# Attention outputs by query with a denominator column, an inner-unit feed-forward and joint self scores in a one-core decoder layer

## The chip, the cores and the metric

The kernel runs on one core of a Trainium2 chip. The metric is device time in microseconds. PE is the matmul engine (TensorE), DVE the vector engine, ACT the scalar engine, POOL GpSimd, and SP issues loads.

## The reference

One decoder layer over 64 sequences (tiles) of 128 tokens, width 128, in float32:

```
x = x + SelfAttn(LN(x))      # 8 heads of 16, 2 key/value heads, window of 32 keys, one sink logit, scale 1/4
x = x + CrossAttn(LN(x), ctx) # 16 heads of 8, 120 context keys
x = x + MoE(LN(x))            # router: top 2 of 16 experts, sigmoid gates, expert width 128
        + Shared(LN(x))       # silu(x Wg) * (x Wu), inner width 256, then Wd
attn: e = exp(scores - m); out = (e @ v) / (e.sum() + exp(sink - m)); out @ Wo + bo
cross: out = softmax(q k / sqrt(8)) @ v; out @ wo + bo
```

## The kernel before, in words

The first and longest phase works through the 64 tiles in a software pipeline. `SKEW` says how many steps behind its tile each stage runs: ln1 -2, the self projections (`sproj`) -1, `self` and ln2 0, the cross projections (`xproj`) 1, `cross` 2, `xout` and ln3 3, `ffn` 4. One step thus holds one stage each of seven neighbouring tiles. `steps_of` writes steps -2 to 4 and 62 to 67 out and puts steps 5 to 61 into a hardware loop on each engine (57 iterations). The order inside a step is written out by hand for each engine, and engines wait for each other by semaphores. An engine takes its instructions strictly in that order. There are no double buffers for most tiles, so a producer also waits for the readers of the step before.

PE's order in a step: self scores (lines 373 and 375: a band mask matmul, then small matmuls for four query blocks, once for each of two key/value heads); first half of the cross scores (352); ln3 transpose (387); cross outputs (395: values as weights, so outputs stand feature by query, then a second set with `ones_x` gives the denominators, spread over the same rows); router (400); second half of the cross scores (352 again, into the banks of the self scores, so it waits for z_s); shared gate and up (406); transposes of z_s (411); cross values (415); transposes of normed rows and context (422, 423, 429); cross output projection (432, waits for `oT_x` of DVE); transposes of z_x, two groups (364); cross and self q and k (440 to 446); expert ranks (450, 451); self outputs (459), denominators from `esink` (461) and `ones_s` (464); transposes of `h_f` (470); third group of 364; self values (478); shared down (483, 484); self output projection (487, waits for `oT_s` of DVE); fourth group of 364.

ACT's order: xT_f (597), eight z_s (602), normed ln2 (587), esink (609), gates, th_f (616), e_s (619), xcT (625), xT_s (630), e_x 0 and 1 (591), q_s and four k_s (640, 642), hT_f (647), q_x and four k_x (652, 654), e_x 2 and 3, normed ln1 and ln3. DVE takes maxima and differences of the scores, reciprocals and products of the attention outputs (769, 773, 834, 841), top two experts, gated products, residual sums and layer norm statistics.

Matmuls in float32 run as two instructions, transposes as one. `tile_position` puts a matmul of few rows or columns into a part of the array.

After the tile loop come a routing table, the expert phase (pairs of 128-row blocks) and a final sum by gates.

## Time and profile before

| | before |
|---|---|
| median of 3 runs (lowest, highest) | 1212.65 us (1212.48, 1212.79) |
| profiled execution, first to last instruction | 1207.0 us |
| mean granted PE clock | 0.968 |

The profiled execution has no total of its own in the record. Its span leaves out what lies before the first and after the last instruction. The page gives each engine's busy time and instruction count; a row of the timeline is a run of equal instructions, with its start from the span's start, the time from the first's start to the last's end, and in brackets idle time ahead of it and what ended it. Starts of consecutive rows are the times to compare, since matmuls overlap. Rows of a sequencer ("PEldq") show the engine's control instructions, which aren't counted as busy.

### The profile page before, as it was taken

The numbers are of one execution on the slowest core, as the hardware profiler recorded it, in microseconds if no ns is written. First come the engines' busy times: TensorE is split into PE (matmuls) and PEld (weight loads), VectorE is DVE, ScalarE is ACT, GpSimd is POOL, SyncE is SP. The second block draws the span as 40 slices with busy tenths as digits, with TensorE's granted clock in tenths as the row PEclk, the third lists the DMA queues.
The fourth block names the chain that finished last, engine by engine and source line by source line (L and its number), as shares of the span: only waits on it lengthen the run. The fifth ranks groups of instructions, "written<-read, shape, count | busy, mean of one in ns | idle before, by whom it ended". The sixth has DMA issues, their size and how long they took to land.

```text
span 1207.0 us, 43962 instructions
## 1 busy us (share of the span) xinstructions
PE 1071.8 (89%) x13539; PEld 754.3 (62%) x13540; DVE 925.2 (77%) x2684; ACT 777.0 (64%) x2332; POOL 547.2 (45%) x1110
## 2 busy tenths in 40 slices
PE   4899999999999999999999999999998578888920
PEld 2567676676776766667676676776766356665610
DVE  2488888888888888888888888888888534444538
ACT  3677777777777777777777777777775234444410
POOL 1144444444444444444444444444443337777740
PEclk9999999999999999999999999999999779999975
DMA  4000000000000000000000000000001033333349
GB/s 163 10 15 20 19 17 17 22 17 17 17 21 17 17 19 19 17 17 19 19 17 17 21 17 17 17 21 17 15 16 50 27 93 104 105 105 104 103 139 318
DMA packets 69215, 55.17 MB, mean 46 GB/s; under 512 B 10432, under 2 KB 63424, under 8 KB 69184
## 3 DMA queue, kind: packets, MB, share of 16 engines
q1 hardware_dynamic: 50944, 31.58, 9.1%
q0 software_dynamic: 8704, 17.91, 4.3%
q10 hardware_dynamic: 9536, 5.30, 1.5%
q8 instruction: 16, 0.26, 0.1%
q14 instruction: 15, 0.12, 0.0%
HBM read 32.66 MB, written 24.20 MB: 47 GB/s over the span
## 4 chain that ended last, share of the span: by engine, by line
PE 54%; issue 16%; DVE 16%; DMA 3%; SPq 2%; DVEq 2%; ACT 1%; POOL 1%; POOLq 0%; ACTq 0%
PE PS L395 10%; PE PS L375 6%; PE PS L352 5%; DVE rden_x L769 5%; PE PS L364 5%; PE PS L532 4%; PE PS L478 3%; PE PS L459 2%; PE PS L483 2%; PE PS L461 2%; PE PS L470 2%; PE PS L400 2%; PE PS L464 2%; PE PS L554 2%; PE PS L373 2%
## 5 line engine op out<-in xcount | busy, mean ns | idle before, releaser
L962 POOL TENSOR_SCALAR var_ln<-mv_ln 128x1 f32<-128x1 f32 x192 | 36.3, 189 | 360.2 <-DVE mv_ln L731 355.9
L994 POOL DMA_INDIRECT sent_rows<-rows_sent,row_i x128 | 130.5, 1019 | 89.3 <-DVE row_i L847 65.2
L1008 POOL DMA_INDIRECT made_rows<-rows_out,rows_in x144 | 137.8, 957 | 66.5 <-issue 37.3
L746 DVE TENSOR_TENSOR z_x<-PS,max_x 128x960 f32<-128x960 f32 x128 | 147.7, 1154 | 8.2
L739 DVE TENSOR_REDUCE max_x<-PS 128x8 f32<-128x960 f32 x128 | 147.8, 1155 | 3.6 <-PE PS L352 3.4
L591 ACT ACTIVATE e_x<-PS 120x512 f32<-120x512 f32 x256 | 141.0, 613 | 8.9 <-PE PS L364 2.2
L364 PE MATMUL PS<-pack_first,z_x 128*120 128x128 f32 x1024 | 143.6, 273 | 0.0
L352 PE MATMUL PS<-k_x,q_x 32*128 32x480 f32 x512 | 139.3, 621 | 1.7 <-ACT z_s L602 1.0
L602 ACT ACTIVATE z_s<-PS,nmax_s 128x64 f32<-128x64 f32 x512 | 112.0, 337 | 14.3 <-DVE nmax_s L758 14.3
L965 POOL TENSOR_TENSOR rstd_ln<-var_ln,minus_half 128x1 f32<-128x1 f32 x192 | 106.3, 554 | 30.0 <-POOL var_ln L962 29.8
L364 PEld LDWEIGHTS PS<-pack_first,z_x 128*120 128x120 f32 x1024 | 117.7, 138 | 0.4 <-issue 0.4
L914 DVE SCALAR_TENSOR_TENSOR g_e<-th_e,PS 128x256 f32<-128x256 f32 x72 | 30.4, 422 | 93.7 <-ACT th_e L678 93.7
L587 ACT ACTIVATE xn_ln<-X,shift_ln,rstd_ln 128x128 f32 (+1 forms) x192 | 94.4, 540 | 6.9 <-POOL shift_ln L968 6.9
L642 ACT ACTIVATE k_s<-PS,bk_half,pack_first 128x128 f32<-128x128 f32 x256 | 95.9, 461 | 0.0
L654 ACT ACTIVATE k_x<-PS,bxk_half,pack_first 128x120 f32<-128x120 f32 x256 | 94.9, 466 | 0.0
L532 PE MATMUL PS<-w_up,xT_e 128*128 x288 | 83.5, 414 | 10.3 <-issue 5.3
L375 PE MATMUL PS<-k_s,q_s 64*32 64x256 f32 x1024 | 84.1, 400 | 0.0
L834 DVE RECIPROCAL rden_s<-PS 128x128 f32<-128x128 f32 x64 | 61.3, 958 | 24.5 <-PE PS L464 18.4
L406 PE MATMUL PS<-pack_third,xT_f 128*128 128x512 f32 x128 | 73.0, 652 | 0.5 <-DVE logit L765 0.5
L597 ACT COPY xT_f<-PS 128x128 f32<-128x128 f32 x64 | 17.0, 265 | 84.7 <-PE PS L387 84.7
L968 POOL TENSOR_SCALAR shift_ln<-mv_ln,rstd_ln 128x1 f32<-128x1 f32 x192 | 50.5, 263 | 41.3 <-POOL rstd_ln L965 41.1
L395 PE MATMUL PS<-e_x,v_x 120*32 120x128 f32 x2048 | 69.2, 276 | 0.0
(149 smaller groups left out, 2508.2 us busy)
## 6 DMA issues: line engine op xcount, KB each, us to landing
rows_in<-sent_rows SPq DMA_DIRECT2D x144, 64.5 KB
back<-made_rows SPq DMA_DIRECT2D x32, 256.0 KB, 5.2
X<-x SPq DMA_DIRECT2D x64, 64.0 KB, 1.7
out<-X ACTq DMA_DIRECT2D x32, 128.0 KB, 5.1
ctx_now<-ctx SPq DMA_DIRECT2D x64, 60.0 KB, 1.8
made_rows<-rows_out,rows_in POOLq DMA_INDIRECT x144, 2.3
w_up<-gate_up SPq DMA_DIRECT2D x1, 2048.0 KB, 7.9
sent_rows<-rows_sent,row_i POOLq DMA_INDIRECT x128, 2.4
```

Source lines behind the costliest of these rows:

```text
L352: mm = pe.matmul(SC[1 - half][:, b, 0:4 * SK], q_x[32 * g:32 * g + 32, :], k_x[32 * g:32 * g + 32, :, :].rearrange("p h k -> p (h k)"), st ...
L364: mm = pe.transpose(TR[c % 2][0:SK, j * P:(j + 1) * P], z_x[:, 4 * c + j, :], ident[:])
L375: mm = pe.matmul(scores[b:b + WIN], q_s[64 * kv:64 * kv + 64, b:b + WIN], k_s[64 * kv:64 * kv + 64, :, b:b + 2 * WIN], start=False, stop=T ...
L395: mm = pe.matmul(M0[32 * g:32 * g + 32, part * P:(part + 1) * P], of(g, hl), e_x[0:SK, 4 * g + hl, :], start=(hl == 0), stop=(hl == 3), ti ...
L532: mm = pe.matmul(GU[(u - 1) % 2][:, a * 2 * EH:(a + 1) * 2 * EH], xT_e[:, a, :], w_up[:].rearrange("p e n -> p (e n)")[:, bass.ds(expert_a ...
L591: nc.scalar.activation(e_x[0:SK, 4 * c:4 * c + 4, :], TR[c % 2][0:SK, :].rearrange("p (h q) -> p h q", q=P), ACT.Exp, scale=1.0 / XD ** 0. ...
L602: z = nc.scalar.activation(z_s[:, h, :], SC[0][:, h // 4, (h % 4) * 2 * WIN:(h % 4 + 1) * 2 * WIN], ACT.Identity, bias=nmax_s[:, h:h + 1])
L739: nc.vector.tensor_reduce(max_x[:, 8 * half:8 * half + 8], SC[1 - half][:, :, 0:4 * SK].rearrange("p b (h k) -> p b h k", k=SK), AX.X, ALU ...
L746: nc.vector.tensor_tensor(z_x[:, part, :].rearrange("p (b h) k -> p b h k", b=2), SC[1 - half][:, :, 0:4 * SK].rearrange("p b (h k) -> p b ...
L965: nc.gpsimd.tensor_tensor(rstd[ln][:], var[ln][:], minus_half[:], ALU.pow).then_inc(S[ln + "_rstd"], 1)
L994: nc.gpsimd.indirect_dma_start(sent[:, :], bass.IndirectOffsetOnAxis(row_i[:, s:s + 1], 0), rows_sent[:, s, :], None).then_inc(S["f_sent"] ...
L1008: nc.gpsimd.indirect_dma_start(made[:, :], bass.IndirectOffsetOnAxis(rows_in[:, u, a, D:W].bitcast(U32), 0), rows_out[:, u, a, :], None).t ...
```

## The change: what it does

Cross and self outputs are computed by query: the exponentials are the weights, and the values, with a column of ones behind each head, are the moving operand, so a head's output and its denominator stand side by side in one row. The separate denominator matmuls go. The self sink becomes the first key slot: z_s takes nmax + sink in its column 0 (DVE, `s_zsink`), z_s from the scores covers columns 1 to 63, v_s has a zero value row there, and `esink` goes. DVE divides into `o_x` and `o_s`, PE transposes each (new matmuls into M0), ACT copies them to `oT_x` and `oT_s`, and the projections follow, at new places in PE's order. Shared gate and up are computed inner unit by token in four matmuls, so `h_f` needs no transposes and `hT_f` goes. Both band matmuls stand ahead of all small score matmuls. Self values are computed in four column tiles of 32. In the router, `hot` is float16 straight from `top_i`, ranks take four small matmuls, and a maximum writes `row_i` directly.

```diff
@@ -368,11 +363,12 @@
...
             read(("x_z", b_x, 2), ("s_z", b_s, 1))
+            scores = [SC[0][:, kv, 0:4 * 2 * WIN].rearrange("p (h k) -> p h k", k=2 * WIN) for kv in range(KV)]
             for kv in range(KV):
-                scores = SC[0][:, kv, 0:4 * 2 * WIN].rearrange("p (h k) -> p h k", k=2 * WIN)
-                pe.matmul(scores, band[:, 0:P], band[:, P:].rearrange("p (a k) -> p a k", a=1).to_broadcast([P, 4, 2 * WIN]), start=True, stop=False)
+                pe.matmul(scores[kv], band[:, 0:P], band[:, P:].rearrange("p (a k) -> p a k", a=1).to_broadcast([P, 4, 2 * WIN]), start=True, stop=False)
+            for kv in range(KV):
                 for b in range(0, P, WIN):
-                    mm = pe.matmul(scores[b:b + WIN], q_s[64 * kv:64 * kv + 64, b:b + WIN],
+                    mm = pe.matmul(scores[kv][b:b + WIN], q_s[64 * kv:64 * kv + 64, b:b + WIN],
                                    k_s[64 * kv:64 * kv + 64, :, b:b + 2 * WIN], start=False, stop=True, tile_position=(64 * kv, b))
...
@@ -389,11 +385,10 @@
...
-            for part, of in ((0, lambda g, hl: v_x[0:SK, g, hl, :]), (1, lambda g, hl: ones_x[0:SK, hl, :])):
-                for hl in range(4):
-                    for g in range(4):
-                        mm = pe.matmul(M0[32 * g:32 * g + 32, part * P:(part + 1) * P], of(g, hl), e_x[0:SK, 4 * g + hl, :],
-                                       start=(hl == 0), stop=(hl == 3), tile_position=(0, 32 * g))
+            for h in range(XH):
+                for b in range(0, P, 32):
+                    mm = pe.matmul(M0[b:b + 32, h * (XD + 1):(h + 1) * (XD + 1)], e_x[0:SK, h, b:b + 32], v_x[0:SK, h, :],
+                                   start=True, stop=True, tile_position=(0, b))
...
@@ -403,9 +398,12 @@
...
             wait(pe, "f_logit", n_f)
-            pe.matmul(M1[:, :], xT_f[:], w_shared[:], start=True, stop=True).then_inc(S["f_gu_ps"], 1)
+            for c in range(4):
+                mm = pe.matmul(M1[:, c * P:(c + 1) * P], w_shared[:, c * P:(c + 1) * P], xT_f[:], start=True, stop=True)
+            mm.then_inc(S["f_gu_ps"], 1)
         if runs("self", i):
             wait(pe, "s_z", n_s)
+            wait(pe, "s_zsink", n_s)
             read(("x_e", b_x, 4), ("s_e", b_s, 1))
...
@@ -428,11 +426,14 @@
...
         if runs("xout", i):
+            wait(pe, "x_o", n_xo)
+            pe.transpose(M0[:, 256:256 + P], o_x[:], ident[:]).then_inc(S["x_oT_ps"], 1)
+        if runs("cross", i):
+            cross_transposes(0)
+            cross_transposes(1)
+        if runs("xout", i):
             wait(pe, "x_oT", n_xo)
             pe.matmul(M0[:, 0:D], oT_x[:], w_xo[:], start=True, stop=True).then_inc(S["x_out_ps"], 1)
-        if runs("cross", i):
-            cross_transposes(0)
-            cross_transposes(1)
 
...
@@ -445,48 +446,42 @@
...
         if runs("ffn", i):
-            wait(pe, "f_hots", n_f)
+            wait(pe, "f_hot", n_f)
             read(("x_v", n_x, 1), ("s_v", n_s, 1), ("f_base", b_f, 1))
-            pe.matmul(M3[:, 0:E], tri[:, 0, :], hots[:], start=True, stop=True)
-            pe.matmul(M3[:, E:2 * E], tri[:, 1, :], hots[:], start=True, stop=True).then_inc(S["f_rank_ps"], 1)
+            for c in range(2):
+                for s in range(2):
+                    mm = pe.matmul(M3[:, c * E:(c + 1) * E], tri[:, c, :], hot[:, s, :], start=(s == 0), stop=(s == 1))
+            mm.then_inc(S["f_rank_ps"], 1)
         if runs("self", i):
             wait(pe, "s_e", n_s)
-            wait(pe, "s_esink", n_s)
             wait(pe, "s_v", n_s)
             read(("x_done", n_xo, 1), ("s_done", b_s, 1))
-            for b in range(P // WIN):
-                for g in range(4):
-                    pe.matmul(M0[32 * g:32 * g + 32, b * WIN:(b + 1) * WIN], v_s[:, b, g // 2, :], e_s[:, g, b * WIN:(b + 1) * WIN],
-                              start=True, stop=True, tile_position=(0, 32 * g))
-            pe.matmul(M0[:, P:2 * P], esink[:].rearrange("p h d -> p (h d)"), ident[:],
-                      start=True, stop=False)
             for g in range(4):
-                mm = pe.matmul(M0[32 * g:32 * g + 32, P:2 * P], ones_s[:], e_s[:, g, :],
-                               start=False, stop=True, tile_position=(0, 32 * g))
+                for b in range(P // WIN):
+                    mm = pe.matmul(M0[b * WIN:(b + 1) * WIN, g * 2 * (HD + 1):(g + 1) * 2 * (HD + 1)], e_s[:, g, b * WIN:(b + 1) * WIN],
+                                   v_s[:, b, g // 2, :, :].rearrange("p l d -> p (l d)"), start=True, stop=True, tile_position=(0, b * WIN))
             mm.then_inc(S["s_pv"], 1)
-        if runs("ffn", i):
-            wait(pe, "f_h", n_f)
-            for c in range(2):
-                mm = pe.transpose(M1[:, c * P:(c + 1) * P], h_f[:, c * P:(c + 1) * P], ident[:])
-            mm.then_inc(S["f_hT_ps"], 1)
         if runs("cross", i):
...
             for b in range(P // WIN):
-                for hl in range(2):
-                    mm = pe.matmul(M3[64 * hl:64 * hl + 64, b * KV * HD:(b + 1) * KV * HD], xT_s[:, b * WIN:(b + 2) * WIN], w_sv[:],
-                                   start=True, stop=True, tile_position=(0, 64 * hl))
+                for c in range(4):
+                    mm = pe.matmul(M3[WIN * c:WIN * (c + 1), b * KV * HD:(b + 1) * KV * HD], xT_s[:, (b + c % 2) * WIN:(b + c % 2 + 1) * WIN], w_sv[:],
+                                   start=True, stop=True, tile_position=(0, WIN * c))
             mm.then_inc(S["s_v_ps"], 1)
         if runs("ffn", i):
-            wait(pe, "f_hT", n_f)
-            pe.matmul(M1[:, 0:D], hT_f[:, 0, :], w_sdown[:, 0, :], start=True, stop=False)
-            pe.matmul(M1[:, 0:D], hT_f[:, 1, :], w_sdown[:, 1, :], start=False, stop=True).then_inc(S["f_dn_ps"], 1)
+            wait(pe, "f_h", n_f)
+            pe.matmul(M1[:, 0:D], h_f[:, 0:P], w_sdown[:, 0, :], start=True, stop=False)
+            pe.matmul(M1[:, 0:D], h_f[:, P:2 * P], w_sdown[:, 1, :], start=False, stop=True).then_inc(S["f_dn_ps"], 1)
+        if runs("self", i):
+            wait(pe, "s_o", n_s)
+            pe.transpose(M0[:, 256:256 + P], o_s[:], ident[:]).then_inc(S["s_oT_ps"], 1)
+        if runs("cross", i):
+            cross_transposes(3)
         if runs("self", i):
...
             pe.matmul(M0[:, 0:D], oT_s[:], w_so[:], start=True, stop=True).then_inc(S["s_out_ps"], 1)
-        if runs("cross", i):
-            cross_transposes(3)
 
...
@@ -599,14 +594,10 @@
...
-                z = nc.scalar.activation(z_s[:, h, :], SC[0][:, h // 4, (h % 4) * 2 * WIN:(h % 4 + 1) * 2 * WIN], ACT.Identity, bias=nmax_s[:, h:h + 1])
+                z = nc.scalar.activation(z_s[:, h, 1:], SC[0][:, h // 4, (h % 4) * 2 * WIN + 1:(h % 4 + 1) * 2 * WIN], ACT.Identity, bias=nmax_s[:, h:h + 1])
...
-        if runs("self", i):
-            wait(act, "s_max", n_s)
-            wait(act, "s_pv", before("self", i))
-            nc.scalar.activation(esink[:], nmax_s[:].rearrange("p (h a) -> p h a", a=1).to_broadcast([P, H, HD]), ACT.Exp, bias=sink).then_inc(S["s_esink"], 1)
...
@@ -628,6 +619,10 @@
...
+        if runs("xout", i):
+            wait(act, "x_oT_ps", done("xout", i))
+            wait(act, "x_out_ps", before("xout", i))
+            nc.scalar.copy(oT_x[:], M0[:, 256:256 + P]).then_inc(S["x_oT"], 1)
...
@@ -641,10 +636,6 @@
...
-        if runs("ffn", i):
-            wait(act, "f_hT_ps", n_f)
-            wait(act, "f_dn_ps", b_f)
-            nc.scalar.copy(hT_f[:].rearrange("p c q -> p (c q)"), M1[:, 0:2 * P]).then_inc(S["f_hT"], 1)
...
@@ -655,6 +646,11 @@
...
             cross_exp(2)
+        if runs("self", i):
+            wait(act, "s_oT_ps", n_s)
+            wait(act, "s_out_ps", before("self", i))
+            nc.scalar.copy(oT_s[:], M0[:, 256:256 + P]).then_inc(S["s_oT"], 1)
+        if runs("cross", i):
             cross_exp(3)
...
@@ -754,8 +747,10 @@
...
-            wait(dve, "s_esink", before("self", i))
...
+            wait(dve, "s_max", n_s)
+            wait(dve, "s_tr", before("self", i))
+            nc.vector.tensor_scalar(z_s[:, :, 0:1], nmax_s[:].rearrange("p (h a) -> p h a", a=1), sink, None, ALU.add).then_inc(S["s_zsink"], 1)
...
@@ -765,12 +760,13 @@
...
-            wait(dve, "x_oT", before("xout", i))
-            nc.vector.reciprocal(rden_x[:], M0[:, P:2 * P]).then_inc(S["x_rden"], 1)
+            wait(dve, "x_o", before("xout", i))
+            nc.vector.reciprocal(rden_x[:], M0[:, 0:XH * (XD + 1)].rearrange("p (h d) -> p h d", h=XH)[:, :, XD:]).then_inc(S["x_rden"], 1)
...
-            wait(dve, "x_out_ps", before("xout", i))
-            nc.vector.tensor_tensor(oT_x[:], M0[:, 0:P], rden_x[:], ALU.mult).then_inc(S["x_oT"], 1)
+            wait(dve, "x_oT_ps", before("xout", i))
+            nc.vector.tensor_tensor(o_x[:].rearrange("p (h d) -> p h d", h=XH), M0[:, 0:XH * (XD + 1)].rearrange("p (h d) -> p h d", h=XH)[:, :, 0:XD],
+                                    rden_x[:].to_broadcast([P, XH, XD]), ALU.mult).then_inc(S["x_o"], 1)
...
@@ -786,22 +782,17 @@
...
-            nc.vector.tensor_copy(top_f[:], top_i[:, 0:2]).then_inc(S["f_topf"], 1)
-        if runs("ffn", i):
-            wait(dve, "f_topf", n_f)
+            wait(dve, "f_rank_ps", b_f)
+            wait(dve, "f_pick", b_f)
...
-                                    top_f[:].rearrange("p (s a) -> p s a", a=1).to_broadcast([P, 2, E]), ALU.is_equal).then_inc(S["f_hot"], 1)
+                                    top_i[:, 0:2].rearrange("p (s a) -> p s a", a=1).to_broadcast([P, 2, E]), ALU.is_equal).then_inc(S["f_hot"], 1)
...
-        if runs("ffn", i):
-            wait(dve, "f_hot", n_f)
-            wait(dve, "f_rank_ps", b_f)
-            nc.vector.tensor_tensor(hots[:], hot[:, 0, :], hot[:, 1, :], ALU.add).then_inc(S["f_hots"], 1)
...
-            nc.vector.tensor_tensor(own_block(v_x), M3[0:SK, 0:P].rearrange("p (g h d) -> p g h d", g=4, h=4),
-                                    bx_v[0:SK, :].rearrange("p (g h d) -> p g h d", g=4, h=4), ALU.add).then_inc(S["x_v"], 1)
+            nc.vector.tensor_tensor(v_x[0:SK, :, 0:XD], M3[0:SK, 0:P].rearrange("p (h d) -> p h d", h=XH),
+                                    bx_v[0:SK, :].rearrange("p (h d) -> p h d", h=XH), ALU.add).then_inc(S["x_v"], 1)
...
@@ -830,21 +821,20 @@
...
-            wait(dve, "s_oT", before("self", i))
-            nc.vector.reciprocal(rden_s[:], M0[:, P:2 * P]).then_inc(S["s_rden"], 1)
+            wait(dve, "s_o", before("self", i))
+            nc.vector.reciprocal(rden_s[:], M0[:, 0:H * (HD + 1)].rearrange("p (h d) -> p h d", h=H)[:, :, HD:]).then_inc(S["s_rden"], 1)
...
-            wait(dve, "s_out_ps", before("self", i))
-            nc.vector.tensor_tensor(oT_s[:], M0[:, 0:P], rden_s[:], ALU.mult).then_inc(S["s_oT"], 1)
+            wait(dve, "s_oT_ps", before("self", i))
+            nc.vector.tensor_tensor(o_s[:].rearrange("p (h d) -> p h d", h=H), M0[:, 0:H * (HD + 1)].rearrange("p (h d) -> p h d", h=H)[:, :, 0:HD],
+                                    rden_s[:].to_broadcast([P, H, HD]), ALU.mult).then_inc(S["s_o"], 1)
...
-            nc.vector.tensor_reduce(row_f[:], picked[:], AX.X, ALU.add).then_inc(S["f_rowf"], 1)
-            wait(dve, "f_rowf", n_f)
...
-            nc.vector.tensor_copy(row_i[:], row_f[:]).then_inc(S["f_row"], 1)
+            nc.vector.tensor_reduce(row_i[:], picked[:], AX.X, ALU.max).then_inc(S["f_row"], 1)
...
@@ -853,8 +843,9 @@
...
-                v = nc.vector.tensor_tensor(v_s[rows, :, :, hl * HD:(hl + 1) * HD], M3[rows, 0:P].rearrange("p (b h d) -> p b h d", h=KV, d=HD),
-                                            b_v[rows, :].rearrange("p (a h d) -> p a h d", a=1, h=KV).to_broadcast([64, P // WIN, KV, HD]), ALU.add)
+                v = nc.vector.scalar_tensor_tensor(out=v_s[rows, :, :, hl, 0:HD], in0=M3[rows, 0:P].rearrange("p (b h d) -> p b h d", h=KV, d=HD), scalar=not_sink[rows, :],
+                                                   in1=bv_keys[rows, :].rearrange("p (a h d) -> p a h d", a=1, h=KV).to_broadcast([64, P // WIN, KV, HD]),
+                                                   op0=ALU.mult, op1=ALU.add)
...
```

Constants, buffers and semaphores follow (`v_s` [P, 4, KV, 2, HD+1], `v_x` [P, XH, XD+1], `o_s`, `o_x` [P, P], a flag `not_sink` that zeroes the value row of the sink slot). Fewer buffers are set up ahead of the loop.

## Rows read from the trace of the kernel before

**Rows 1.** The page, part 1: busy time of each engine, share of the span, instructions.
```profile
PE 1071.8 (89%) x13539; PEld 754.3 (62%) x13540; DVE 925.2 (77%) x2684; ACT 777.0 (64%) x2332; POOL 547.2 (45%) x1110
```

**Rows 2.** Table by stretches (stretch, length, busy time of each engine, PE clock, DMA).
```profile
100.00:500.00 400.00, 393.62 (x5606) 277.72 (x5598) 351.01 (x1018) 306.31 (x935) 179.60 (x426) 1.00 0.06 18
```

**Rows 3.** Timeline, 500 to 515 us, PE: start us, us, engine, line, operation, count.
```profile
499.83 0.60 PE L411 MATMUL PS<-pack_first,z_s 128*128 128x128 f32 x4
...
503.22 0.46 PE L459 MATMUL PS<-e_s,v_s 128*32 128x32 f32 x32 [0.23 <-DVE X L810]
...
503.61 0.49 PE L461 MATMUL PS<-pack_first,esink 128*128 128x128 f32 x2
...
504.66 0.60 PE L364 MATMUL PS<-pack_first,z_x 128*120 128x128 f32 x4
...
506.99 0.27 PE L373 MATMUL PS<-band 128*128 128x256 f16 x1
...
507.19 0.64 PE L375 MATMUL PS<-k_s,q_s 64*32 64x256 f32 x8
...
508.54 1.07 PE L352 MATMUL PS<-k_x,q_x 32*128 32x480 f32 x4
...
509.54 0.33 PE L387 MATMUL PS<-pack_first,xn_ln 128*128 128x128 f32 x1
...
509.80 1.08 PE L395 MATMUL PS<-e_x,v_x 120*32 120x128 f32 x32
...
511.68 0.40 PE L400 MATMUL PS<-pack_second,xT_f 128*128 128x16 f32 x2
...
512.01 1.07 PE L352 MATMUL PS<-k_x,q_x 32*128 32x480 f32 x4
...
513.01 1.13 PE L406 MATMUL PS<-pack_third,xT_f 128*128 128x512 f32 x2
...
513.98 0.60 PE L411 MATMUL PS<-pack_first,z_s 128*128 128x128 f32 x4
```

**Rows 4.** The same timeline, ACT.
```profile
501.29 0.27 ACT L630 COPY xT_s<-PS 128x128 f32<-128x128 f32 x1
...
503.00 0.37 ACT L640 ACTIVATE q_s<-PS,b_q 128x128 f32<-128x128 f32 x1 [0.25 <-PE PS L446]
...
503.27 1.50 ACT L642 ACTIVATE k_s<-PS,bk_half,pack_first 128x128 f32<-128x128 f32 x4
...
504.86 0.37 ACT L647 COPY hT_f<-PS 128x256 f32<-128x256 f32 x1
...
505.13 0.37 ACT L652 ACTIVATE q_x<-PS,pack_first 128x128 f32<-128x128 f32 x1
...
506.73 1.11 ACT L591 ACTIVATE e_x<-PS 120x512 f32<-120x512 f32 x2
...
507.69 0.92 ACT L587 ACTIVATE xn_ln<-X,shift_ln,rstd_ln 128x128 f32 x2
...
509.98 0.27 ACT L597 COPY xT_f<-PS 128x128 f32<-128x128 f32 x1 [1.37 <-PE PS L387]
...
510.14 1.75 ACT L602 ACTIVATE z_s<-PS,nmax_s 128x64 f32<-128x64 f32 x8
```

**Rows 5.** Timeline of PE, 507.15 to 507.30 us: what has started by then.
```profile
507.19 0.42 PE L375 MATMUL PS<-k_s,q_s 64*32 64x256 f32 x4
```

**Rows 6.** Timeline, 500 to 515 us, DVE.
```profile
504.52 0.96 DVE L834 RECIPROCAL rden_s<-PS 128x128 f32<-128x128 f32 x1
...
505.52 0.29 DVE L841 TENSOR_TENSOR oT_s<-PS,rden_s 128x128 f32<-128x128 f32 x1
```

**Rows 7.** Line 207 (end of the loop body), 505.9 to 506.6 us, PE's sequencer.
```profile
L207 PEldq ALU_OP  x1: 32/32/32, 506.0 to 506.0; - x1
L207 PEldq COMPARE_BRANCH  x1: 208/208/208, 506.1 to 506.1; - x1
```

**Rows 8.** Line 229 (semaphore waits), 506.55 to 506.65 us, PE's sequencer.
```profile
L229 PEldq FUSED_REGOPS  x1: 37/37/37, 506.6 to 506.6; - x1
```

More of the change, by code:

```diff
@@ L59 @@
 AHEAD = 4
-CONSTANTS = 16
+CONSTANTS = 11
 EARLY = 6
@@ L430, in step @@
                 if runs("xout", i):
-                    wait(pe, "x_oT", n_xo)
-                    pe.matmul(M0[:, 0:D], oT_x[:], w_xo[:], start=True, stop=True).then_inc(S["x_out_ps"], 1)
+                    wait(pe, "x_o", n_xo)
+                    pe.transpose(M0[:, 256:256 + P], o_x[:], ident[:]).then_inc(S["x_oT_ps"], 1)
                 if runs("cross", i):
@@ L435, in step @@
                     cross_transposes(1)
+                if runs("xout", i):
+                    wait(pe, "x_oT", n_xo)
+                    pe.matmul(M0[:, 0:D], oT_x[:], w_xo[:], start=True, stop=True).then_inc(S["x_out_ps"], 1)
                 if runs("xproj", i):
```

47 lines of the change are left out of this document (21 added, 26 removed).

## The prediction

> **What bounds the kernel now.** I read the head of the page first [rows 1]: PE is busy for 89% of the span, and no other engine reaches 80%. The table by stretches [rows 2] puts the work in one long, even loop: in a stretch of 400 us PE is busy for 393.6 us at a granted clock of 1.00. So the next view is one step of that loop on PE [rows 3]. The same group of transposes (line 411) starts at 499.83 and at 513.98, so a step takes 14.15 us. The loop body runs 57 times (steps 5 to 61), some 806 us of the profiled 1207. The rest is the expert phase and the final sum, which the change doesn't touch, and about ten unrolled steps.
>
> The reader should see in [rows 3] that PE goes from one group to the next almost without gaps, but that its order is tied to ACT at two places. First, the second half of the cross scores (line 352, at 512.01) overwrites banks that z_s reads. The chain to it is ln3 transpose (line 387, 509.54), xT_f copy (509.98), eight z_s (510.14 for 1.75, so to 511.89) and then line 352 at 512.01 [rows 3, 4]. From 387 to 352 this chain takes 2.47 us, however long PE's work between them is. Second, from q_s at 503.00 ACT works without a rest through k_s, q_x, k_x and the two last e_x until 507.69 [rows 4].
>
> **The change part by part.** I follow the loop that must close in each step: PE from the self scores (A, line 373) to the q and k projections, then ACT from q_s on, then PE to the next A. Before, the first part, 506.99 to the next q_s at 503.00 + 14.15, takes 10.16, and the second, 503.00 to 506.99, takes 3.99; together 14.15.
>
> *Joint self scores.* Now each half costs a band matmul until the first small tile starts, 507.19 - 506.99 = 0.20, and about 0.57 for the eight small instructions; twice that is the 1.55 from 506.99 to line 352 at 508.54 [rows 3]. The eight are two waves: four start together and last 0.42, all eight last 0.64 [rows 5, 3]. With both bands first and the eight 64x32 tiles of both halves in one wave, the block costs 0.11 (a second band, 256 columns of half the passes) + 0.20 + 0.57 + 0.03 = 0.91, so -0.64. If the waves stay four wide but overlap, -0.41; if the halves don't overlap at all, -0.25. Line 352's four instructions (two row groups) take 1.00 until line 387 [rows 3] with 0.61 for each, so row groups do overlap, and I take -0.64.
>
> *Cross outputs by query.* 64 instructions of 128 columns become 128 of 9 columns. The nearest row is line 459: 32 small instructions from 503.22 to 503.61, or 12.2 ns each [rows 3]. 128 of them take 1.56 us at most, against the 1.88 of line 395 now (509.80 to line 400). Whatever is saved lies inside the 2.47 us chain through xT_f and z_s, so on the path it is worth 0. It starts to cost only where the 128 take more than about 1.9 us, 15 ns each.
>
> *Shared feed-forward.* 8 instructions of 128 columns take the place of 2 of 512. Line 411's four take 0.60 with 0.27 for one, a step of 0.11; the first pair after small tiles has a step of 0.21 (line 461: 0.49 for two) [rows 3]. That is 0.21 + 7 x 0.11 = 0.98, against 0.97 now: +0.01 to +0.03, I take +0.03. Two transposes of h_f, the esink matmul and its ones matmuls (lines 461, 464, 470, together 1.05 from 503.61 to line 364 at 504.66) go, and a transpose of o_s comes. All this lies in the second part, where PE will be waiting for ACT (below), so it is worth 0. The value projection in 32 small instructions (0.39 like line 459) and the two more rank matmuls lie there too.
>
> *Output of cross attention.* A transpose of o_x is one more PE step, +0.11. Its copy is put into ACT behind xT_s (501.29, [rows 4]). A copy of 128 columns there lets the next start after 0.16 (xT_f to z_s) and lasts 0.27, and PE reacts about 0.11 later (511.89 to 512.01) [rows 3, 4]. That gives 501.29 + 0.16 + 0.27 + 0.11 = 501.83 for w_xo, while PE without the wait is there after 18 steps of 0.11 from line 411 at 499.83 (4 of it, 2 for the cross values, 3 transposes, o_x, 8 cross transposes), 501.81, and now its weights can't be loaded ahead (0.1). +0.15, between 0 and 0.2. DVE is early here: its reciprocal was 0.96 us for 128 columns [rows 6], and for 16 columns it can't exceed that.
>
> *Output of self attention.* This is the term that decides. Before, DVE wrote oT_s itself, at 505.52 to 505.81 [rows 6], and PE went on. Now DVE writes o_s, PE transposes it, and **ACT** copies it, placed in ACT's order behind q_s, k_s, q_x, k_x and the third e_x. The work ahead of it, by [rows 4]: q_s 503.00 to k_s 503.27; k_s four at about 0.34, 1.37 (hT_f then waited for PE until 504.86; hT_f is gone, so q_x starts at 504.64 rather than 505.13, -0.49); the e_x after k_x moves with it from 506.73 to 506.24; one e_x 0.48 (half of 506.73 to 507.69). So the copy starts at 506.72, ends at 506.99, and w_so can be issued at 507.10. That is 4.10 after q_s. PE's own work would let w_so start at about 505.5: the next A at 506.99, less the 1.05 of lines 461 to 470 and 0.2 for the narrower value tiles, plus 0.11 for the o_s transpose, less w_so's own 0.3. That is 1.6 us before 507.10, so PE waits.
>
> Then there is the end of the loop body. w_so is now the last matmul of the body, so everything PE's sequencer does between two iterations comes after its wait. [rows 7, 8] show that work: a register operation at 506.0, the branch at 506.1 that takes 0.21, then register operations and semaphore checks until 506.6 + 0.04: about 0.65. Before it was hidden: oT_s was there at 505.81 [rows 6], the sequencer went on at once, and the band matmul was executed at 506.99 after queued transposes. Now PE's queue is empty behind w_so, and the next band matmul starts some 0.68 after w_so rather than 0.33. So the second part takes 4.10 + 0.68 = 4.78 against 3.99: +0.79 (+0.44 if the branch stayed hidden).
>
> *Smaller DVE edits.* Removed: top_f, hots, row_f and most of two reciprocals (0.96 each now [rows 6]), so over 1.5 us a step; added: one sink column. DVE isn't on the loop above, so 0. They cost nothing as long as logit is there before line 406: max, subtraction and logit end about 0.2 us ahead of it by the same row durations.
>
> **Sum.** -0.64 + 0 + 0.03 + 0.11 + 0.15 + 0.79 = +0.44 us a step. Over 57 iterations +25 us. In the unrolled steps there is no branch to expose, so 0.08 each, under 1 us in all. 1207.0 + 25.5 = 1232.5 of span; the runs lie 5.65 above the profiled span, so **1238 us**. A step would take 14.59.
>
> **Rivals.**
> 1. *The scores don't run eight wide.* -0.41 or -0.25 in place of -0.64: +0.67 to +0.83 a step, 38 to 47 us, 1251 to 1260. The same mechanism as the forecast.
> 2. *The branch stays hidden* (the sequencer gets to it before w_so is released, or jumps quicker). +0.09 a step, 5 us: 1218; if the cross output's copy costs nothing either, 1209 to 1210. Against it: in [rows 6, 7] the loop's end comes right after oT_s is written, a wait of w_so, while w_so itself is executed later: the sequencer holds at such a wait and passes nothing by it.
> 3. *PE decides, and the change is faster.* If oT_s were copied when o_s is ready, w_so would follow PE's own order, with the second part at 2.85 (505.85 less 503.00) instead of 4.78: a step of 12.66, -85 us, **1128**. It decides if the copy is done within 2.4 us of q_s; the rows have at least 3.24 us of ACT work ahead of it. In favour: PE is busy 89%, and the change takes over 1.5 us off it in each step.
> 4. *Small matmuls have a floor.* [rows 3] give 12.2 ns for a small instruction of line 459, but that burst has only 32. If 256 loads and matmuls in a row are slower, say 25 ns a matmul (two issued with 12 ns each), the cross outputs take 3.2 us, 1.3 over the chain that hides them: 74 us more, about 1312. The Trainium skill has such a rule ("TensorE: Matmul & The Clock Gate", the part on 56 ns instead of 53.3 ns): start to start never falls below about 25 ns however few the columns. It would give the same 3.2 us. Line 459's 12.2 ns speaks against it as a rule over four column tiles together; for one tile alone it would fit.
>
> **How the numbers follow.** The forecast with its first rival 0.70 (0.48 for the eight-wide case); rival 2 0.12; rival 3 with other ways to a clear gain 0.11; rival 4 0.07. The range runs from 1211 (rival 2 with part of its second half) to 1262 (rival 1's end). It leaves out rivals 3 and 4. The cases whose sign is that of the forecast have their own range, 1230 to 1262. Within 0.2% (2.4 us), about what this kernel's runs can tell from no change, is the low part of rival 2: 0.05. Slower 0.78, faster 0.17.
>
> **What would show it.** PE's busy share should fall although its waits rise: w_so (the self output matmul) waits for ACT's oT_s for over 1 us in each step, and the second cross scores wait for z_s. The first band matmul should start 0.6 to 0.7 after w_so, with the branch between them. Both bands should be followed by one block of about 0.6. DVE's busy time falls by over 1.5 us a step. The step should be 14.6. I'd be wrong if ACT has the oT_s copy done by the time PE has the fourth group of transposes done, if line 406's matmuls wait for logit, if the 128 cross matmuls take over 1.9 us, or if the granted clock in the loop falls below 1.00, since PE will idle over 2 us of each step.

## The result, and the profile after

The changed kernel takes 1366.19 us (median of 4 runs, 1359.84 to 1368.18); beside it the kernel before took 1212.57 us (4 runs, 1212.21 to 1212.79). The ratio is 1.1265, with a 95% interval of 1.1236 to 1.1294: 12.65% slower, or 153.6 us. Forecast were 1238 us and a range of 1211 to 1262. So the direction was right, the size was six times too small, and the time lies outside the range. All ratios here are of fast runs; one run of experiment e10 (1294.02 us) counts as slow and is left out of its ratio.

The profiled execution took 1359.84 us. These are its span, the share of each engine, and the line of 40 slices with the granted clock of PE in tenths, against [rows 1]:

```profile
span 1358.0 us, 53822 instructions
PE 1115.4 (82%) x18531; PEld 829.0 (61%) x18532; DVE 835.4 (62%) x2551; ACT 756.0 (56%) x2332; POOL 549.1 (40%) x1110
PEclk9888788798779978797879968897869758999975
```

PE's share fell from 89% to 82%, as forecast, and DVE is busy for 90 us less. But PE's busy time rose by 44 us although its work shrank, and the clock line is no longer nines. The table by stretches shows why. Its columns are stretch, length, then busy us (instructions) of PE, PE's weight loads, DVE, ACT and POOL, then granted clock, DMA share and GB/s:

```profile
200.00:800.00 600.00, 529.07 (x9934) 396.02 (x9935) 396.60 (x1222) 377.45 (x1187) 229.54 (x539) 0.83 0.05 16
520.00:535.00 15.00, 12.60 (x279) 9.36 (x280) 10.88 (x35) 10.99 (x36) 6.75 (x16) 1.00 0.06 21
534.00:537.00 3.00, 2.51 (x25) 1.00 (x25) 1.46 (x4) 1.52 (x5) 2.02 (x4) 0.99 0.13 44
537.00:540.00 3.00, 3.00 (x133) 2.72 (x135) 2.81 (x6) 2.29 (x10) 1.61 (x6) 0.50 0.00 0
540.00:543.00 3.00, 3.00 (x10) 1.60 (x9) 2.45 (x10) 0.20 (x1) 1.01 (x3) 0.50 0.00 0
```

The loop, which ran at a granted clock of 1.00 throughout [rows 2], now has a mean of 0.83: it changes between 2.4 GHz (1.00) and 1.2 GHz (0.50). The fall at 537 comes right behind a step in which PE was busy for 12.6 of 15 us; in the kernel before, it was busy for 393.6 of 400.

The timeline of PE shows one step at full clock and the start of the next (start, us, engine, line, operation, tiles, count, then the idle time before it and what ended it). It answers to [rows 3]:

```profile
520.54 0.39 PE L368 MATMUL PS<-band 128*128 128x256 f16 x2 [0.17 <-issue]
520.86 0.66 PE L371 MATMUL PS<-k_s,q_s 64*32 64x256 f32 x16
521.45 1.07 PE L347 MATMUL PS<-k_x,q_x 32*128 32x480 f32 x4
522.46 0.33 PE L383 MATMUL PS<-pack_first,xn_ln 128*128 128x128 f32 x1
522.71 1.26 PE L390 MATMUL PS<-v_x,e_x 120*32 120x9 f32 x128
523.90 0.40 PE L395 MATMUL PS<-pack_second,xT_f 128*128 128x16 f32 x2
524.86 1.07 PE L347 MATMUL PS<-k_x,q_x 32*128 32x480 f32 x4 [0.56 <-ACT z_s L597]
525.86 1.16 PE L402 MATMUL PS<-xT_f,pack_third 128*128 128x128 f32 x8
526.86 0.60 PE L409 MATMUL PS<-pack_first,z_s 128*128 128x128 f32 x4
...
534.32 0.49 PE L484 MATMUL PS<-pack_second,oT_s 128*128 128x128 f32 x2 [1.49 <-ACT oT_s L652]
534.98 0.39 PE L368 MATMUL PS<-band 128*128 128x256 f16 x2 [0.17 <-issue]
536.89 0.47 PE L383 MATMUL PS<-pack_first,xn_ln 128*128 128x128 f32 x1
539.66 1.97 PE L347 MATMUL PS<-k_x,q_x 32*128 32x480 f32 x4
541.56 2.08 PE L402 MATMUL PS<-xT_f,pack_third 128*128 128x128 f32 x8
556.24 0.47 PE L383 MATMUL PS<-pack_first,xn_ln 128*128 128x128 f32 x1
```

From band to band (line 368, 520.54 to 534.98) this step takes 14.44 us, where 14.59 was forecast and 14.15 was the step before. In the next one the same four cross scores take 1.97 instead of 1.07 and the same eight shared matmuls 2.08 instead of 1.16. From line 383 at 536.89 to line 383 at 556.24 it takes 19.35. Between 200 and 800 us line 383 stands 36 times, first at 204.8 and last at 786.3, so the mean step there is 16.61.

The chain on ACT, with q_s and w_so's copy, answers to [rows 4]:

```profile
530.23 0.37 ACT L635 ACTIVATE q_s<-PS,b_q 128x128 f32<-128x128 f32 x1 [0.48 <-PE PS L447]
530.49 1.50 ACT L637 ACTIVATE k_s<-PS,bk_half,pack_first 128x128 f32<-128x128 f32 x4
531.87 0.38 ACT L643 ACTIVATE q_x<-PS,pack_first 128x128 f32<-128x128 f32 x1
532.12 1.51 ACT L645 ACTIVATE k_x<-PS,bxk_half,pack_first 128x120 f32<-128x120 f32 x4
533.46 0.65 ACT L586 ACTIVATE e_x<-PS 120x512 f32<-120x512 f32 x1
533.94 0.33 ACT L652 COPY oT_s<-PS 128x128 f32<-128x128 f32 x1
```

The waits of PE from 200 to 800 us (what waits, for what: total us, times, longest):

```profile
PE PS L484 <- ACT oT_s L652: 53.8, 36, 1.5
PE PS L347 <- ACT z_s L597: 11.2, 20, 0.6
PE PS L368 <- issue: 6.3, 36, 0.2
```

And PE's sequencer behind w_so, which answers to [rows 7, 8]:

```profile
L207 PEldq ALU_OP  x1: 32/32/32, 534.3 to 534.3; - x1
L207 PEldq COMPARE_BRANCH  x1: 208/208/208, 534.4 to 534.4; - x1
L229 PEldq FUSED_REGOPS  x1: 37/37/37, 534.9 to 534.9; - x1
```

Every wait is where the prediction put it: 1.5 us in each step for ACT's copy of oT_s, 0.56 before the second cross scores (the view names it in 20 of the 36 steps; in the slow step shown, the cross outputs at 537.29 last 1.90 us and fill it), and the loop's branch between w_so and the band.

**Where 153.6 us are.** In the profiled executions the 57 steps of the loop, from line 387 at 99.17 to 905.89 before and from line 383 at 102.24 to 1052.38 after, grew by 143.4 us. 57 x (14.44 - 14.15) = 17 us of them are longer steps at full clock, and the other 127 are steps at the lower clock. Ahead of the loop and behind it lie another 7.6 us; the last 2.6 are what the medians differ by beyond these two spans (1358.0 and 1207.0). That the second term is the clock's, and that PE's waits bring the clock down, is what the experiments have to show.

### The profile page after: what moved, and what is told of

It reads as the page before. It is cut to its first block, busy times and chain, and to the rows that moved or that the text cites. A ratio compares the mean times of both kernels' runs of the same rounds, so it can differ in the third digit from the quotient of the medians.

```text
span 1358.0 us, 53822 instructions
## 1 busy us (share of the span) xinstructions
PE 1115.4 (82%) x18531; PEld 829.0 (61%) x18532; DVE 835.4 (62%) x2551; ACT 756.0 (56%) x2332; POOL 549.1 (40%) x1110
## 4 chain that ended last, share of the span: by engine, by line
PE 59%; ACT 17%; issue 12%; DMA 3%; DVE 3%; SPq 2%; POOL 1%; ACTq 1%; DVEq 0%; POOLq 0%
PE PS L347 13%; PE PS L402 8%; PE PS L359 5%; ACT k_s L637 5%; PE PS L390 4%; ACT z_s L597 4%; ACT k_x L645 4%; PE PS L409 3%; PE PS L371 3%; PE PS L527 3%; PE PS L484 2%; PE PS L368 2%; PE PS L413 2%; PE PS L383 2%; ACT oT_s L652 1%
## 5 line engine op out<-in xcount | busy, mean ns | idle before, releaser
L347 PE MATMUL PS<-k_x,q_x 32*128 32x480 f32 x512 | 182.7, 798 | 19.7 <-ACT z_s L597 19.7
L586 ACT ACTIVATE e_x<-PS 120x512 f32<-120x512 f32 x256 | 155.6, 640 | 11.1 <-PE PS L359 10.6
L359 PE MATMUL PS<-pack_first,z_x 128*120 128x128 f32 x1024 | 159.9, 294 | 0.0
L402 PEld LDWEIGHTS PS<-xT_f,pack_third 128*128 128x128 f32 x512 | 94.3, 276 | 64.5 <-issue 40.4
L359 PEld LDWEIGHTS PS<-pack_first,z_x 128*120 128x120 f32 x1024 | 128.8, 149 | 2.6
L597 ACT ACTIVATE z_s<-PS,nmax_s 128x63 f32<-128x63 f32 x512 | 112.0, 338 | 9.6 <-DVE nmax_s L750 9.6
L402 PE MATMUL PS<-xT_f,pack_third 128*128 128x128 f32 x512 | 111.0, 385 | 0.5 <-DVE logit L760 0.5
L484 PE MATMUL PS<-pack_second,oT_s 128*128 128x128 f32 x128 | 31.9, 331 | 94.7 <-ACT oT_s L652 94.7
L390 PEld LDWEIGHTS PS<-v_x,e_x 120*32 120x32 f32 x8192 | 94.1, 130 | 13.7 <-issue 9.3
L390 PE MATMUL PS<-v_x,e_x 120*32 120x9 f32 x8192 | 100.7, 190 | 1.8 <-issue 1.6
```

The source lines that it names most:

```text
L347: mm = pe.matmul(SC[1 - half][:, b, 0:4 * SK], q_x[32 * g:32 * g + 32, :], k_x[32 * g:32 * g + 32, :, :].rearrange("p h k -> p (h k)"), st ...
L359: mm = pe.transpose(TR[c % 2][0:SK, j * P:(j + 1) * P], z_x[:, 4 * c + j, :], ident[:])
L390: mm = pe.matmul(M0[b:b + 32, h * (XD + 1):(h + 1) * (XD + 1)], e_x[0:SK, h, b:b + 32], v_x[0:SK, h, :], start=True, stop=True, tile_posit ...
L402: mm = pe.matmul(M1[:, c * P:(c + 1) * P], w_shared[:, c * P:(c + 1) * P], xT_f[:], start=True, stop=True)
L586: nc.scalar.activation(e_x[0:SK, 4 * c:4 * c + 4, :], TR[c % 2][0:SK, :].rearrange("p (h q) -> p h q", q=P), ACT.Exp, scale=1.0 / XD ** 0. ...
L597: z = nc.scalar.activation(z_s[:, h, 1:], SC[0][:, h // 4, (h % 4) * 2 * WIN + 1:(h % 4 + 1) * 2 * WIN], ACT.Identity, bias=nmax_s[:, h:h ...
```

## Experiments

The theory (waits): PE now idles for over 2 us in each step, and this lowers its clock. The main rival (narrow): the 128 nine-column matmuls lower it, by giving the array less to do at one place. Times below are beside runs of the kernel before on the same chip. A *filler* is a spare 128-column matmul of the identity into a bank that is overwritten next; a float32 matmul is two instructions in the trace, so six fillers are twelve of about 0.11 us. The numbers of instructions below are those of the trace.

### e1: six fillers ahead of w_so, in the long wait

```
+    for _ in range(6):
+        pe.matmul(PS[:, 0, 0:P], ident[:], ident[:], start=True, stop=True)
     wait(pe, "s_oT", n_s)
     pe.matmul(M0[:, 0:D], oT_s[:], w_so[:], ...)
```

> The changed kernel with six extra 128-column float32 matmuls per step (results unused, 1.3 us) in the place where PE waits for the copy of oT_s. Theory W (waits): PE's idle time in each step lets the clock fall. Then the filled wait holds it: granted clock about 1.00 in the loop, every step 14.44 us as in the undisturbed steps of the changed kernel, 1228 to 1240 us in all. Theory N (narrow): the many matmuls of 9 columns let it fall, whatever the waits. Then the clock stays as uneven as it is, about 1360 us.

Measured: 1263.59 us, ratio 1.0432 (1.0411 to 1.0453). That is 103 us less for added work alone; steps at full clock stay at 14.44. The narrow matmuls are all still there. It missed the 1228 to 1240 of the waits theory, since steps of 14.44 and of 16.0 to 16.1 take turns (mean 15.14, clock 0.95). Waits of 0.56, 0.17 and 0.15 us a step were left; e6 fills these too.

### e2: ACT copies oT_s behind the second k_x

```
     for h in range(...):
         ... k_x ...
+        if h == 1 and runs("self", i):
+            self_copy()
...
-    if runs("self", i):
-        wait(act, "s_oT_ps", n_s)
-        ...
-        nc.scalar.copy(oT_s[:], M0[:, 256:256 + P])...
```

> The changed kernel with ACT's copy of oT_s moved from behind the third e_x to behind the second k_x. The projection can then be issued 2.95 us after q_s instead of 4.09, a step at full clock is 13.3 instead of 14.44. Theory W: PE idles about 1 us less in a step, the clock stays at or near 1.00, 1160 to 1185 us in all. Theory N: the clock falls as often as before; the step is 13.3 at full clock but about 15.5 in the mean, near 1290 us. If the queue of ACT weren't what holds the projection, nothing would change at all (1360).

Measured: 1234.31 us, ratio 1.0191 (1.0167 to 1.0214). The waits of PE from 200 to 800 us:

```profile
PE PS L347 <- ACT z_s L602: 23.0, 41, 0.6
PE PS L484 <- ACT oT_s L587: 13.2, 41, 0.3
PE PS L368 <- issue: 7.6, 41, 0.2
```

The wait of w_so fell from 1.5 to 0.32 and the step at full clock to 13.27, so ACT's order did set the second part of the loop. No work was added here, and the clock rose from 0.83 to 0.90 with the shorter wait. But the mean step is 14.60: with 1.05 us of waits left, the kernel is still 1.9% slower than before, although its step at full clock is 0.88 shorter. The 1160 to 1185 us of the waits theory were missed, since they took that rest for harmless.

### e3: the kernel before, with a late copy by ACT put in

DVE writes o_s, ACT copies it to oT_s behind the third e_x, and w_so is the last matmul of the body. All else is the kernel before, with its wide matmuls.

```
-    nc.vector.tensor_tensor(oT_s[:], M0[:, 0:P], rden_s[:], ALU.mult).then_inc(S["s_oT"], 1)
+    nc.vector.tensor_tensor(o_s[:], M0[:, 0:P], rden_s[:], ALU.mult).then_inc(S["s_o"], 1)
...
+    wait(act, "s_o", n_s)
+    ...
+    nc.scalar.copy(oT_s[:], o_s[:]).then_inc(S["s_oT"], 1)
```

> The kernel before, all its wide matmuls kept, with one thing of the change alone: DVE writes o_s, ACT copies it to oT_s behind the third e_x, and the projection is the last matmul of the step. hT_f is still in ACT's queue, so the copy ends about 4.5 us after q_s and the next step starts at 5.2 instead of 3.99: 15.4 us a step at full clock, 1284 us. Theory N: the clock stays at 1.00 and the time is that, 1275 to 1295. Theory W: PE now idles over 1.5 us a step and the clock falls, 1350 us or more.

Measured: 1348.95 us, ratio 1.1155 (1.1108 to 1.1202). Its stretch from 200 to 800, and its waits there:

```profile
200.00:800.00 600.00, 561.49 (x7207) 391.69 (x7203) 453.56 (x1302) 400.34 (x1235) 231.05 (x546) 0.93 0.05 16
```

```profile
PE PS L489 <- ACT oT_s L661: 24.1, 36, 0.7
PE PS L459 <- DVE X L815: 8.1, 36, 0.2
PE PS L373 <- issue: 6.3, 36, 0.2
```

The late copy makes a step of 15.42 at full clock and a mean of 16.50 at a clock of 0.93, with no nine-column matmul in the kernel. So waits alone bring the clock down. The total is near the change's by a different sum, though: hT_f and the split scores are still there, so 1.27 us a step (72 us in all) is the longer step at full clock, and 1.08 us a step is the clock's, against 0.29 and 2.17 in the change. With 1.07 us of waits a step, e3 shows about half of the change's loss by the clock, whose waits are 2.2 us.

### e4: the kernel before, with narrow cross outputs put in

The 64 wide instructions of the cross outputs become 128 of 16 columns on a constant tile. Cross attention's values are left out of this kernel.

```
-    ... pe.matmul(M0[32 * g:32 * g + 32, part * P:(part + 1) * P], of(g, hl), e_x[0:SK, 4 * g + hl, :], ...)
+    ... pe.matmul(M0[32 * g:32 * g + 32, 16 * h:16 * h + 16], e_x[0:SK, h, 32 * g:32 * g + 32], flat[0:SK, :], ...)
```

> The kernel before, with the 64 wide instructions of the cross outputs replaced by 128 of 16 columns on constant ones (this leaves the cross attention's values out; the outputs are all ones). Nothing else differs, the waits stay where they are. PE gets a gap of about 0.7 us there before the second cross scores, which wait for z_s. Theory W: too little idle time to matter, the clock stays at 1.00, a step 14.15 us, 1210 to 1216 us. Theory N: the clock falls in the loop, over 1300 us.

Measured: 1200.75 us, ratio 0.9922 (0.9893 to 0.9951). Its stretch from 200 to 800, and its one wait there:

```profile
200.00:800.00 600.00, 572.96 (x11327) 401.28 (x11327) 529.05 (x1550) 464.94 (x1421) 273.88 (x647) 1.00 0.06 19
```

```profile
PE PS L352 <- ACT z_s L601: 23.6, 43, 0.6
```

The clock stays at 1.00 and the step is 13.94 throughout. It is 0.21 shorter than before where 14.15 was expected: from the third norm's transpose to the second cross scores it takes 2.41 instead of 2.47, and the self outputs no longer wait 0.23 for DVE [rows 3], so that q_s to the band takes 3.84 instead of 3.99. The one wait that is left (0.55 us a step, second cross scores for z_s) costs no clock. The narrow matmuls by themselves don't lower the clock.

### e5: e2 with the remaining waits filled

Two fillers ahead of the second cross scores, two ahead of w_so, one behind it.

```
+    for _ in range(2):
+        pe.matmul(PS[:, 4, 0:P], ident[:], ident[:], start=True, stop=True)
...
```

> The kernel of the early copy with spare float32 matmuls of 128 columns in PE's three gaps: two before the second cross scores, two before the self output projection, one behind it (1.1 us, results unused). Its steps at full clock were 13.27, the mean 14.59. If idle time of PE is what lets the clock fall, the granted clock is about 1.00 in the loop, the step 13.3 to 13.4 and the total 1160 to 1175 us, faster than the kernel before by 3 to 4%. If the matmuls of 9 columns are enough once PE has no slack elsewhere, the clock still falls and the total stays above 1210.

Measured: 1161.94 us, ratio 0.9583 (0.9566 to 0.9599). The stretch from 200 to 800:

```profile
200.00:800.00 600.00, 599.31 (x12917) 466.80 (x12915) 488.02 (x1535) 470.69 (x1493) 287.28 (x679) 1.00 0.06 19
```

The steps are 13.28 long. Five spare matmuls a step took 72 us off e2, while its step at full clock (13.27) stayed as it was. Beside the changed kernel, this is the same computation in 204 us less.

### e6: the change as it is, all its waits filled

```
+    for _ in range(2):
+        pe.matmul(PS[:, 4, 0:P], ident[:], ident[:], start=True, stop=True)
     ... second cross scores ...
+    for _ in range(6):
+        pe.matmul(PS[:, 0, 0:P], ident[:], ident[:], start=True, stop=True)
     ... w_so ...
+    for _ in range(1):
+        pe.matmul(PS[:, 0, 0:P], ident[:], ident[:], start=True, stop=True)
```

> The changed kernel with all its gaps filled in the same way: two spare matmuls before the second cross scores, six before the self output projection, one behind it. The first filling (one gap) left 14.44 and 16.05 in turn. Waits theory: clock 1.00, all steps 14.44 to 14.5, 1228 to 1236 us, which is what the prediction's sum gives without its clock error. Narrow theory: still steps of 16 us, 1250 us or more.

Measured: 1229.67 us (1225.48 to 1238.3), ratio 1.0159 (1.013 to 1.0188).

```profile
200.00:800.00 600.00, 593.45 (x12230) 465.98 (x12226) 451.23 (x1412) 431.91 (x1371) 263.89 (x625) 1.00 0.06 18
```

This is the changed kernel with its order, its late copy and its exposed branch, at full clock: a step of 14.44 throughout, and 17 us over the kernel before. It splits the result: 136.5 us of 153.6 are the clock's (134 by the two ratios), 17 the longer step's. Its profiled execution also has the 7.6 us outside the loop back: 400.5 us lie there, against 407.9 in the change and 400.3 before.

### e7: e3 and e4 together

Late copy and narrow cross outputs in the kernel before; cross attention's values are left out here too. It asks whether narrow matmuls make the waits' effect worse.

```
 e3's edits
 e4's edits
```

> The kernel before with both the late ACT copy and the narrow cross outputs (these on constant ones: the cross attention's values are left out). Alone, the late copy gave a mean step of 16.45 (15.42 at full clock) and the narrow matmuls 13.94 at full clock throughout. If only waits count, the two together keep the late copy's picture, a step of about 16.3, 1330 to 1350 us. If narrow matmuls make the fall worse once there are waits, the steps at low clock are more and longer, the granted clock in the loop goes from 0.93 to about 0.85 and the total over 1370.

Measured: 1350.26 us, ratio 1.1152 (1.1102 to 1.1202). Its stretch from 200 to 800, and its waits there:

```profile
200.00:800.00 600.00, 551.38 (x9577) 371.32 (x9579) 458.83 (x1330) 404.31 (x1248) 235.36 (x555) 0.91 0.05 16
```

```profile
PE PS L488 <- ACT oT_s L660: 25.6, 37, 0.8
PE PS L352 <- ACT z_s L601: 14.3, 26, 0.6
PE PS L373 <- issue: 6.4, 37, 0.2
```

The step at full clock is 15.22 and the mean 16.30, so the clock takes 1.08 us a step, as in e3, and the total of e3 (1348.95) isn't changed; the more than 1370 us of the other theory did not come. The comparison isn't clean, though. At full clock e7 would be 0.20 us a step shorter than e3, 11 us in all, but over all 57 steps of the profiled executions the two take the same (932.5 and 931.6 us, line 387 from its third to its sixtieth). And the narrow matmuls open a third wait here, for z_s, as in e4. So a small part of narrow matmuls in the fall, beside waits, is not ruled out.

### e8: e5 with w_so at the head of the next step

```
 def step(i):
+    wait(pe, "s_oT", b_s)
+    pe.matmul(M0[:, 0:D], oT_s[:], w_so[:], ...)
...
-    wait(pe, "s_oT", n_s)
-    pe.matmul(M0[:, 0:D], oT_s[:], w_so[:], ...)
```

> The early copy with filled gaps (13.29 us a step, 1162 us), with the self output projection moved from the end of the loop body to the head of the next one, so PE's sequencer does its branch before it waits for the copy of oT_s. If the exposed branch costs what the prediction says, the next band matmul follows the projection after 0.33 instead of 0.66 us: 12.95 a step, 19 us less, about 1143 us. If the 0.66 came from somewhere else (a drain of PE, a semaphore), the step stays 13.3.

Measured: 1149.97 us, ratio 0.9491 (0.9475 to 0.9507), the best version of all. Its PE timeline (w_so is line 364, the band 371, the transpose of the third norm 386):

```profile
510.57 0.49 PE L364 MATMUL PS<-pack_second,oT_s 128*128 128x128 f32 x2
510.90 0.38 PE L371 MATMUL PS<-band 128*128 128x256 f16 x2
513.08 0.32 PE L386 MATMUL PS<-pack_first,xn_ln 128*128 128x128 f32 x1 [0.20 <-ACT xn_ln L588]
```

The band now follows w_so after 0.33 instead of 0.66 us: the other 0.33 was the loop's branch, exposed only because a waiting instruction stood ahead of it. The step shrank by 0.09 and not by 0.33, since the third norm's xn_ln is the next thing that is late. Those 0.09 are 5 us of the 12 gained. In the profiled executions another 7 us lie ahead of the loop, where e5 has one step of 20.14 us with the clock at its lower level for part of it, and e8 one of 14.26 at 1.00. Whether the edit has a part in that wasn't tested.

### e9: e5 with the self scores in two halves again

```
     for kv in range(KV):
         pe.matmul(scores[kv], band[:, 0:P], ..., start=True, stop=False)
-    for kv in range(KV):
         for b in range(0, P, WIN):
             mm = pe.matmul(scores[kv][b:b + WIN], q_s[...], k_s[...], start=False, stop=True, tile_position=(64 * kv, b))
```

> The same filled kernel (1162 us) with the self scores put back: a band matmul and its small matmuls for one half, then for the other. The prediction's term is 0.64 us a step on the path: 13.93 a step, 36 us more, about 1198 us. If the scores were hidden behind something else, nothing changes.

Measured: 1200.94 us, ratio 0.9915 (0.99 to 0.9931), a step of 13.93 at a clock of 1.00. Its PE timeline at the first half (the second repeats it):

```profile
501.29 0.28 PE L368 MATMUL PS<-band 128*128 128x256 f16 x1
501.50 0.64 PE L370 MATMUL PS<-k_s,q_s 64*32 64x256 f32 x8
```

The joint scores are worth 0.65 us a step, 39 us in all. This term of the change is a clear gain, and the price of 0.64 was right.

### e10: the small gaps filled, the long wait left open

```
+    for _ in range(2):
+        pe.matmul(PS[:, 4, 0:P], ident[:], ident[:], start=True, stop=True)
     ... second cross scores, ..., w_so ...
+    for _ in range(1):
+        pe.matmul(PS[:, 0, 0:P], ident[:], ident[:], start=True, stop=True)
```

> The changed kernel with only its small gaps filled (two spare matmuls before the second cross scores, one behind the self output projection); the long wait for oT_s, 1.5 us, stays open. Filling the long wait alone gave 1264, filling all 1230. If any idle time counts alike, this gives a part of the gain by its length, about 0.7 of 2.2 us: 1310 to 1330 us. If one long wait is what lets the clock fall, 1350 to 1366.

Measured: 1288.4 us (1273.91 to 1294.02), ratio 1.0583 (1.0523 to 1.0643).

```profile
PE PS L487 <- ACT oT_s L657: 56.8, 38, 1.5
```

The 1.5 us wait is whole in every step, yet some 80 us are back (the four runs differ by 20): most steps are 14.45, with pairs of about 15.3 and 18.2 between. Filling about 0.7 us of small gaps gave some 80 us, filling most of the long wait 103 (e1), both 137 (e6). The effects don't add, and both expectations were too pessimistic.

**Together.** Waits of PE in one step, the step at full clock, the mean step, and the granted clock from 200 to 800 us (waits are those of over 0.1 us that the view of waits names, per step at full clock):

| kernel | waits, us | at full clock | mean | clock |
|---|---|---|---|---|
| before | 0.23 | 14.15 | 14.15 | 1.00 |
| change | 1.49 + 0.56 + 0.17 | 14.44 | 16.61 | 0.83 |
| e3 | 0.67 + 0.23 + 0.17 | 15.42 | 16.50 | 0.93 |
| e7 | 0.69 + 0.55 + 0.17 | 15.22 | 16.30 | 0.91 |
| e2 | 0.32 + 0.56 + 0.17 | 13.27 | 14.60 | 0.90 |
| e10 | 1.5 | 14.45 | 15.52 | 0.92 |
| e1 | 0.15 + 0.56 + 0.17 | 14.44 | 15.14 | 0.95 |
| e4 | 0.55 | 13.94 | 13.94 | 1.00 |
| e8 | 0.20 | 13.19 | 13.19 | 1.00 |
| e5 | none | 13.28 | 13.28 | 1.00 |
| e9 | none | 13.93 | 13.93 | 1.00 |
| e6 | none | 14.44 | 14.44 | 1.00 |

The waits theory holds: every kernel whose waits are filled keeps 1.00 with all its narrow matmuls, a shorter wait without any filler raises the clock (e2), and waits put into the kernel before take it away (e3). The narrow rival falls as the cause: narrow matmuls are neither enough (e4, e5, e6) nor needed (e3). No simple sum of waits gives the loss, though: e2 and e3 have the same 1.05 to 1.07 us, and lose 1.33 and 1.08 a step.

## Why the prediction was wrong

**What bounds the kernel: right.** The loop was priced as a cycle from the band to q_s and back. Measured at full clock, the first part is 520.54 to 530.23 = 9.69 (forecast 9.81) and the second 530.23 to 534.98 = 4.75 (forecast 4.78).

**Joint self scores: right.** From the band to the cross scores, 520.54 to 521.45, are 0.91, as forecast, with all sixteen small instructions in 0.66. e9 gives 0.65 us for the edit. Rival 1 (not eight wide) fell.

**Cross outputs: right, and cheaper than the bound.** 128 instructions take 522.71 to 523.90 = 1.19 us, 9.3 ns each, where 1.56 was the upper bound. The chain from line 383 to the second cross scores takes 2.40 (forecast 2.47), so what was saved became the 0.56 wait. Rival 4 (a floor, 1312 us) fell. The Trainium skill ("TensorE: Matmul & The Clock Gate", the part "Wait — 56ns, not 53.3ns?") has starts at least about 25 ns apart; the trace doesn't agree for four column tiles side by side. Its 25 ns may hold for a single tile, which no run here shows. The total of 1366 lies nearer to rival 4's time than to the forecast, but for another reason.

**Shared feed-forward: right.** 525.86 to 526.86 is 1.00, +0.03.

**Output of cross attention: nearly right.** From line 409 (526.86) to q_s (530.23) are 3.37 us, against 3.17 from line 411 to q_s in [rows 3, 4]: +0.20 instead of +0.26.

**Output of self attention: right.** From q_s to w_so 4.09 (forecast 4.10), from w_so to the band 0.66 (forecast 0.68), with the branch between them. Rival 2 (the branch stays hidden) fell; e8 shows what hiding it gives. Rival 3 (PE decides) was not what this order does, but it told where the gain lay: with the copy early and the gaps filled (e5, e8) the kernel is 4 to 5% faster than before, at a step of 13.28 and 13.19 where rival 3 had 12.66, and 1162 and 1150 us where it had 1128.

**DVE: right in the main.** A reciprocal of 16 columns takes 252 ns and one of 8 columns 207, against 0.96 us for 128 [rows 6]. No wait of PE in the loop is for DVE. Only the size was a little off: DVE is busy for 1.4 us a step less (89.8 us over 64 tiles), where over 1.5 was forecast, since the sink column and a slower write of v_s (346 ns against 283) came.

**The sum: +0.29 measured at full clock for +0.44 forecast.** The difference is -0.06 in the cross output's part, -0.07 in the chain, -0.03 in the second part, and rounding. At full clock this gives 1230 (e6) for the 1238 forecast.

**The step that failed** is none of these but the one missing from the sum. The prediction's own last sentence named it: the granted clock could fall below 1.00 "since PE will idle over 2 us of each step". It stood there as a danger, without a price, a chance or a place in the range. All terms were taken from rows at 1.00 [rows 2] of a kernel in which PE hardly ever idles, and carried over to one in which it idles for 2.2 us in 14.4. That was worth 136.5 us, eight times the 17 us that the sum's own terms came to (25 were forecast). The trace of the kernel before held a price: in its opening, at the lower clock, the same matmul takes 430 ns that takes 273 in the loop (last section). So the direction came from the priced terms and was no luck, but nearly nine tenths of the loss came by a way that the sum had at nothing.

The Trainium skill ("TensorE: Matmul & The Clock Gate", "A second HAM failure mode: psum-queue depth-cycling") tells of a kernel whose short idle times between groups of matmuls make the clock gate go back and forth between its levels. The trace agrees, with 1.00 and 0.50 by turns and a mean of 0.83. The forecast drew on that page for rival 4 and not for this.

**What stays open.** The runs show that short waits in each step lower the clock and that filling them restores it. They don't show how many, how long, or how close together they must be: e4 has 0.55 us in each step at no cost, e2 and e3 lose differently for nearly the same sum, and in e1 short and long steps take turns. A filler both closes a wait and adds work to PE, and the runs don't tell these apart; e2 alone shortens a wait without it. Whether narrow matmuls deepen a fall that waits have begun stays open too (e7). Why single steps differ (in the change 14.4 to 19.4 us) wasn't settled either.

## What to carry to other kernels

When a change makes another engine's in-order queue decide in a loop that PE used to fill, price PE's clock too: here the longer step cost 17 us directly and the clock 136 us, and a change that looked like +2% was +13%. Put a copy that PE waits for where its input is ready and not at the end of ACT's queue, keep the waiting matmul from being the last of a loop body, and fill what gaps remain with spare matmuls: together these turned the same computation from 1366 into 1150 us. Look at the granted clock and at a step's length together; a mean step that no single step has is a sign of two clock levels.
